# A recurrence with routed experts: the high half taken from the high products alone, row scatters in four parts, a shorter tail list

**Trace summary.** One profiled execution on the slowest core, in us unless ns is written; L12 is line 12 of the kernel. 1 busy time (PEld: TensorE's weight loads), 2 busy tenths in 40 slices (PEclk: granted clock), 3 DMA queues, 4 the chain that ended last, 5 costly groups with the idle time before them and its releaser, 6 DMA issues.

```text
span 1028.3 us, 59198 instructions
## 1 busy us (share of the span) xinstructions
PE 911.7 (89%) x25693; PEld 858.4 (83%) x25693; DVE 455.4 (44%) x2586; ACT 510.1 (50%) x2875; POOL 151.6 (15%) x132
## 2 busy tenths in 40 slices
PE   6767677998999999999999989999989999998795
PEld 4555556998989898899989989898989989897685
DVE  4676765343443444343442434434442434435442
ACT  5676765454544555454453534545553544444343
POOL 0000000011121112111111112111120111112122
PEclk7555555998989999797985879999995989889898
DMA  5666564011110111111110011101110111101111
GB/s 156 171 166 182 166 179 156 25 20 30 17 32 15 28 23 22 24 17 29 19 32 13 15 29 17 32 15 36 17 28 16 17 25 19 26 15 29 24 29 22
DMA packets 35087, 49.68 MB, mean 48 GB/s; under 512 B 5616, under 2 KB 21488, under 8 KB 34800
## 3 DMA queue, kind: packets, MB, share of 16 engines
q1 hardware_dynamic: 26736, 36.26, 12.9%
q0 software_dynamic: 8096, 9.71, 6.2%
HBM read 35.57 MB, written 12.47 MB: 47 GB/s over the span
## 4 chain that ended last, share of the span: by engine, by line
PE 86%; ACT 6%; issue 3%; DVE 2%; another core or an unknown queue 2%; DMA 1%; SPq 0%; POOLq 0%; ACTq 0%; DVEq 0%
PE bank L476 24%; PE bank L543 22%; PE bank L548 17%; PE bank L493 11%; PE bank L502 7%; ACT hi L697 4%; PE bank L451 1%; PE bank L459 1%; PE bank L389 1%; PE bank L420 0%; DMA arena<-w_all 0%; ACT w_hi L690 0%; DVE arena L940 0%; DMA out<-y_sb,place_now 0%
## 5 line engine op out<-in xcount | busy, mean ns | idle before, releaser
L697 ACT ACTIVATE hi<-bank 128x4 f16<-128x4 f32 x1024 | 178.6, 174 | 449.3 <-PE bank L548 422.9
L1006 DVE TENSOR_TENSOR lo<-bank,hi 128x4 f16<-128x4 f32 x1024 | 166.3, 162 | 510.4 <-ACT bank L698 494.2
L543 PE MATMUL bank<-hi,wh_hi 128*128 128x2 f16 x4096 | 259.4, 167 | 85.2 <-ACT hi L697 76.8
L543 PEld LDWEIGHTS bank<-hi,wh_hi 128*128 128x128 f16 x4096 | 216.1, 102 | 126.9 <-ACT hi L697 111.8
L548 PE MATMUL bank<-lo,wh_hi 128*128 128x2 f16 x4096 | 258.6, 167 | 0.0
L543 PE MATMUL bank<-hi,wh_lo 128*128 128x2 f16 x4096 | 246.3, 164 | 0.0
L1167 POOL DMA_INDIRECT out<-y_sb,place_now x82 | 116.1, 1416 | 610.7 <-ACT y_sb L684 428.3
L502 PE MATMUL bank<-wh_hi 128*128 128x256 f16 (+3 forms) x738 | 195.7, 271 | 0.1
L476 PE MATMUL bank<-x_T,w_hi 128*128 128x64 f16 x2944 | 179.9, 197 | 7.8 <-issue 4.9
L543 PEld LDWEIGHTS bank<-hi,wh_lo 128*128 128x128 f16 x4096 | 179.3, 98 | 0.0
L548 PEld LDWEIGHTS bank<-lo,wh_hi 128*128 128x128 f16 x4096 | 176.1, 99 | 0.1
(11 more groups left out here) (147 smaller groups left out, 1207.4 us busy)
## 6 DMA issues: line engine op xcount, KB each, us to landing
arena<-w_all SPq DMA_DIRECT2D x96, 256.0 KB, 2.8
xrow<-expert_rows SPq DMA_DIRECT2D x84, 66.0 KB
early<-xT SPq DMA_DIRECT2D x16, 128.0 KB
out<-y_sb,place_now POOLq DMA_INDIRECT x82, 3.2
expert_rows<-pad SPq DMA_DIRECT2D x1, 528.0 KB, 7.3
expert_rows<-rows,slot POOLq DMA_INDIRECT x32
arena<-wh_in SPq DMA_DIRECT2D x1, 256.0 KB, 3.0
arena<-wx_in SPq DMA_DIRECT2D x1, 256.0 KB, 3.0
```

What stands on the lines that cost most here:

```text
L543: pe.matmul(preact(i, tt)[:, B * m:B * m + B], w[:, k, m * P:(m + 1) * P], hi[:, pi, k, B * pt:B * pt + B], start=False, stop=False, skip_ ...
L697: act.activation(hi[:, i, :, B * tt:B * tt + B], src, ACT.Tanh, scale=1 / SCALE).then_inc(s_hi, 1)
L1006: v.tensor_tensor(lo[:, i, :, B * tt:B * tt + B], h32[:, 4 * (tt % 2):4 * (tt % 2) + 4].rearrange("p (c b) -> p c b", c=2), hi[:, i, :, B ...
```

**Starting point.**

| | before |
|---|---|
| median of 3 runs | 1038.79 us (1030.1, 1038.79, 1059.51) |
| the profiled execution | 1030.1 us, its span 1028.3 us |
| mean granted TensorE clock | 0.835 |
| PE busy / VectorE busy / ScalarE busy | 89% / 44% / 50% |

**Reference program.**

```python
xW = jnp.einsum('ntd,dh->nth', x, Wx) + b          # 2 sequences, 1024 steps, 256 columns
def step(prev_h, xw_t):
    next_h = jnp.tanh(xw_t + prev_h @ Wh)
    return (next_h, next_h)
_, hs = jax.lax.scan(step, h0, jnp.swapaxes(xW, 0, 1))
...
logits = x_flat @ gate_w.T                          # x_flat: the 2048 rows of hs
top_v, top_i = jax.lax.top_k(logits, K)             # K = 2 of E = 8 experts
probs = jax.nn.softmax(top_v.astype(jnp.float32), axis=-1).astype(logits.dtype)
...
def body(acc, ws):
    wge, wue, wde, we = ws
    hidden = jax.nn.silu(x_flat @ wge.T) * (x_flat @ wue.T)   # 1024 columns
    return (acc + we[:, None] * (hidden @ wde.T), None)
...
x = x + _L0_ffn_ref(_L0_cond_ref(x, cond_1024, L0_cond_Wx, L0_cond_Wh, L0_cond_b), L0_ffn_gate_w, L0_ffn_wg, L0_ffn_wu, L0_ffn_wd)
```

**Modification.**

- The tanh that writes `hi` of a step reads the preactivation when only the 8 products of `hi` are in it. TensorE issues these 8 products for the next step ahead of the 4 products of `lo` of this step; the second tanh (`h32`) reads the sum after those 4, and `lo = h32 - hi` stays. The preactivations lie in three PSUM banks in turn, not two, and `h32` moves from PSUM to SBUF. The input projection of a block takes 36 matmuls instead of 24 of fewer columns.
- The rows of a block are scattered in four indirect DMAs of 64 rows, at steps 2, 5, 9 and 12 of a period of 24, not in two of 128 rows at once. The counts of rows are taken four steps behind the last of them.
- The list for the tail holds only the number of the expert pair; a slice of the tail is computed from `taken` and `have` as in the earlier pairs. The first slice of the list is made one pair's work earlier, and TensorE reads the loop ends inside the last fixed pair.
- The filler still goes to 16 units in a step.

```diff
-TURN_ROWS_AT = (2, 3)
-TANH_AT, RANK_AT, COUNT_AT, X_HI_AT = 12, 14, 26, 22
+TURN_ROWS_AT = (3, 4)
+TANH_AT, RANK_AT, X_HI_AT = 12, 14, 22
...
-ADD_AT = (16, 22)
+ADD_AT, SCATTER_AT = (16, 22), (2, 5, 9, 12)
...
-    def scatter_step(blk):
-        return blk * STEPS + TICKS + 1 + late(blk)
+    def scatter_steps(blk):
+        n = blk * STEPS + TICKS + 1 + late(blk)
+        return [m for m in range(n, n + 2 * PERIOD) if (m - START) % PERIOD in SCATTER_AT][:4]
+
+    def count_step(blk):
+        return scatter_steps(blk)[3] + 4
...
+        h32 = sb("h32", [P, 8], F32)
...
-        def preact(i, t):
-            c = i * P + (t // 2) * 4
-            return xw[t % 2][:, c:c + 4]
+        def preact(n):
+            blk, t = divmod(n, STEPS)
+            c = blk % 2 * P + t // 3 * 2 * B
+            return xw[n % 3][:, c:c + 2 * B]
...
-                sp.wait_ge(s_sc, 32 * groups)
+                sp.wait_ge(s_sc, 64 * groups)
...
+            def hi_products(n):
+
+                blk, tt = divmod(n - 1, STEPS)
+                pe.wait_ge(s_hi, n + 1)
+                for w in (wh_hi, wh_lo):
+                    for m in range(2):
+                        for k in range(2):
+                            mm = pe.matmul(preact(n)[:, B * m:B * m + B], w[:, k, m * P:(m + 1) * P],
+                                           hi[:, blk % 2, k, B * tt:B * tt + B], start=False, stop=False,
+                                           skip_group_check=True)
+                mm.then_inc(s_zh, 1)
...
-                pe.wait_ge(s_hi, n + 1)
-                for w in (wh_hi, wh_lo):
-                    for m in range(2):
-                        for k in range(2):
-                            pe.matmul(preact(i, tt)[:, B * m:B * m + B], w[:, k, m * P:(m + 1) * P],
-                                      hi[:, pi, k, B * pt:B * pt + B], start=False, stop=False, skip_group_check=True)
+                if not last and tt in (2, 3, 4):
+                    pe.wait_ge(s_clr, 3 * blk + tt + 2)
+                if n + 1 < T:
+                    hi_products(n + 1)
+                else:
+                    pe.wait_ge(s_hi, T + 1)
                 pe.wait_ge(s_lo, n + 1)
                 for m in range(2):
                     for k in range(2):
-                        mm = pe.matmul(preact(i, tt)[:, B * m:B * m + B], wh_hi[:, k, m * P:(m + 1) * P],
+                        mm = pe.matmul(preact(n)[:, B * m:B * m + B], wh_hi[:, k, m * P:(m + 1) * P],
                                        lo[:, pi, k, B * pt:B * pt + B], start=False, stop=False, skip_group_check=True)
                 mm.then_inc(s_pre, 1)
...
+            to = []
+
+            def load_ends():
+                pe.wait_ge(s_ls, ENDS)
+                to.extend(end_of(pe, j) for j in range(J))
+
             for p in range(NPAIR + 1, DYN):
-                whole_pair(p, p % J)
-            pe.wait_ge(s_ls, ENDS)
-            to = [end_of(pe, j) for j in range(J)]
+                whole_pair(p, p % J, load_ends if p == DYN - 1 else None)
...
+            def hi_of(n):
+
+                blk, tt = divmod(n, STEPS)
+                act.wait_ge(s_zh, n + 1)
+                src = preact(n).rearrange("p (c b) -> p c b", c=2)
+                act.activation(hi[:, blk % 2, :, B * tt:B * tt + B], src, ACT.Tanh, scale=1 / SCALE).then_inc(s_hi, 1)
+
             def step(blk, i, tt):
                 n = blk * STEPS + tt
                 p, o = pair_of(n)
+                if n + 1 < T:
+                    hi_of(n + 1)
                 act.wait_ge(s_pre, n + 1)
-                src = preact(i, tt).rearrange("p (c b) -> p c b", c=2)
-                act.activation(hi[:, i, :, B * tt:B * tt + B], src, ACT.Tanh, scale=1 / SCALE).then_inc(s_hi, 1)
-                act.activation(h32[:, 4 * (tt % 2):4 * (tt % 2) + 4], preact(i, tt), ACT.Tanh,
+                act.activation(h32[:, 4 * (tt % 2):4 * (tt % 2) + 4], preact(n), ACT.Tanh,
                                scale=1 / SCALE).then_inc(s_h32, 1)
...
+            def listed_slice(p):
+
+                j = v.value_load(which[0:1, bass.ds(p - DYN, 1)], min_val=0, max_val=J - 1)
+                whole_slice(p, bass.ds(j * 2, 2))
...
-                    o = v.scalar_tensor_tensor(out=first[:, 1:J + 1, :], in0=before[:].unsqueeze(2).to_broadcast([P, J, 2]),
-                                               scalar=float(R), in1=taken[:].rearrange("p (j s) -> p j s", s=2),
-                                               op0=ALU.mult, op1=ALU.add)
-                elif k in (11, 15):
-                    a = first if k == 11 else have
-                    o = v.tensor_tensor(hop[:], a[:, 1:J + 2, :], a[:, 0:J + 1, :], ALU.subtract)
-                elif k in (12, 16):
-                    o = v.tensor_tensor(tmp4, ge4, hop4, ALU.mult)
-                elif k in (13, 17):
-                    o = v.tensor_reduce((start2 if k == 13 else stop2)[:], tmp4, AX.X, ALU.add)
-                elif k == 14:
-                    o = v.scalar_tensor_tensor(out=start2[:], in0=h2, scalar=float(R), in1=start2[:],
-                                               op0=ALU.mult, op1=ALU.add)
-                elif k == 18:
-                    o = v.scalar_tensor_tensor(out=stop2[:], in0=start2[:], scalar=float(R), in1=stop2[:],
-                                               op0=ALU.add, op1=ALU.min)
+                    o = v.tensor_copy(which[:], pair_at[:])
...
             def list_and_slice(n):
-                if n < 4:
-                    lists(8 + 3 * n, min(11 + 3 * n, LISTED))
-                if n == 4:
-                    listed_slice(DYN, 0)
+                if n == 0:
+                    whole_slice(DYN, slice(0, 2))
+                if n == 1:
+                    lists(8, LISTED)
...
-            def scatter_rows(blk):
-
+            def scatter_rows(blk, n):
+
+                half, k = divmod(n, 2)
                 pool.wait_ge(s_rt, RT * blk)
-                for k in range(2):
-                    pool.indirect_dma_start(rows_dram, bass.IndirectOffsetOnAxis(ap=slot[:, k:k + 1], axis=0),
-                                            rows[:, k, :], None).then_inc(s_sc, 16)
+                pool.indirect_dma_start(rows_dram, bass.IndirectOffsetOnAxis(ap=slot[:, half, k:k + 1], axis=0),
+                                        rows[half * R:(half + 1) * R, k, :], None).then_inc(s_sc, 16)
...
-                if blk and n == scatter_step(blk):
-                    scatter_rows(blk)
+                if blk and n in scatter_steps(blk):
+                    scatter_rows(blk, scatter_steps(blk).index(n))
```

More of the change, by code:

```diff
@@ L66, in build @@
     ROWP = H + PAD
-    RT = 21
+    RT = 22
     NPAIR = (T - START) // PERIOD
@@ L73, in build @@
     BIG = 1.0e6
-    FAR = 4 * E * REGION
+    SEEDS = -(-STEPS // 3) * 2 * B
     assert KC == 2 and B == 2 and HC * R * 2 == 512 and (T - START) % PERIOD == 0 and START > 2 * NCH + PERIOD - 24
@@ L91, in rows_at @@
     def rows_at(blk):
-        return [tt for tt in range(4, STEPS) if not busy_act(blk * STEPS + tt)][:4]
+        return [tt for tt in range(5, STEPS) if not busy_act(blk * STEPS + tt)][:4]
     def late(blk):
-        return max(0, rows_at(blk)[3] + 1 - RANK_AT)
+        return max(1, rows_at(blk)[3] + 1 - RANK_AT)
     def x_hi_at(blk):
         return [tt for tt in range(X_HI_AT, STEPS) if not busy_act(blk * STEPS + tt)][0]
-    def scatter_step(blk):
-        return blk * STEPS + TICKS + 1 + late(blk)
+    def scatter_steps(blk):
[3 more added lines that the diff above has]
+        return scatter_steps(blk)[3] + 4
     def slice_step(p):
@@ L107, in counted @@
         n = slice_step(p)
-        return max(0, sum(blk * STEPS + COUNT_AT < n for blk in range(1, NBLK)))
+        return sum(count_step(blk) < n for blk in range(1, NBLK))
     with ExitStack() as ctx:
@@ L139, in build @@
         b_sb = sb("b_sb", [P, 2], F32)
-        seed_cols = early[:, 4 * H:4 * H + P]
+        seed_cols = early[:, 4 * H:4 * H + SEEDS]
         seed = seed_cols.rearrange("p (t c b) -> p t c b", c=2, b=B)
@@ L159, in build @@
         st = sb("st", [P, 8], F32)
-        slot = sb("slot", [P, 2], I32)
+        slot = sb("slot", [R, 2, 2], I32)
         tok = sb("tok", [P, 1], F32)
@@ L166, in build @@
         trash = sb("trash", [P, 1], F32)
-        have = sb("have", [P, J + 2, 2], F32)
-        have_now = have[:, 1:J + 1, :].rearrange("p j s -> p (j s)")
+        have = sb("have", [P, E], F32)
         taken = sb("taken", [P, E], F32)
@@ L178, in build @@
         row_now = sb("row_now", [1, 2], I32)
-        thr = sb("thr", [P, TOK // R], F32)
         tri4 = sb("tri4", [P, J, J], F32)
-        hcol = sb("hcol", [P, WL], F32)
-        need = sb("need", [P, E], F32)
+        hcol = sb("hcol", [1, WL], F32)
+        need = sb("need", [P, E], I32)
         nh = sb("nh", [P, J, 2], F32)
         nj = sb("nj", [P, J], F32)
[L187 to L194, removed]
+        upto = sb("upto", [P, J], F32)
```

(129 more changed lines are left out.)

3 lines of the change are left out of this document (removed).

**Outcome.** Slower: a run takes 7.9% more time than it did.

The changed kernel takes 1114.49 us in the median of 12 runs (1099.11 to 1138.22), against 1031.48 us in the median of 12 runs of the kernel before. The ratio is 1.079, with a 95% interval of 1.071 to 1.087: slower by 8%, where 950 us had been forecast. The profiled execution took 1116.49 us, its span is 1114.7 us; its mean granted clock is 0.748, where the other eleven runs have 0.723 to 0.770, and the one profiled before has 0.835. A ratio here compares only the faster executions of each kernel (those within 1.5% of its fastest), so it can differ by a per cent from the ratio of the medians.

A forecast was written before the change was run, and what follows sets the result against it. Bounds: the recurrence chain for 203 steps, then TensorE with stalls at scatters, then a tail waiting for slices. 1038.8 - 15 - 50 - 17 - 7 gives about 950 us, 8 times in 10 between 918 and 988 us.

The forecast's parts named there:

- four smaller scatters, kept away from the adds: Recurrence from 173 to 930 us: spreading the scatters leaves short stalls and removes most clock drops, gaining 50 of 72 us.
- The 72 us that it missed in the stretch before: Kernel before, 821 steps from 173 to 930 us: 757 us taken against 685 us undisturbed; the excess was laid to scatters.
- a stand of 3 us into each of 13 blocks: Recurrence from 173 us: ScalarE stands still about 3 us per block around the second scatter and the add behind it.
- slow case: Each 64-row scatter stops ScalarE 3.2 us; four per block in 13 blocks add 125 us, about 1125 us; slower: 0.03.
- The loop of the early stage: First 203 steps (173 us), bound by the recurrence chain: 0.79 us a step falls to 0.72, gaining about 15 us.
- The 17 us for a shorter step in the stretch: From 173 to 930 us: high halves ready a step early cut 0.834 to about 0.81 us a step, 15 to 20 us.
- The pauses at the adds: ScalarE's pauses at adds, 173 to 930 us: partly hidden by early high halves, within the 15 to 20 us gain.
- The tail's short list: Tail, TensorE busy 4.06 of 10 us waiting for a slice: short list and earlier slice give about 7 us.

**Why the prediction was wrong.**

**The main cause of the loss.** The change cuts the two scatters of a block into four but makes nothing wait for the steps at which they stand in the program. In 9 of 13 blocks GpSimd issues all four 1.2 us apart, mostly right behind an add, and while it issues, ScalarE hardly gets on. A row of an add and four scatters cost 5.4 us, the earlier rows of two scatters 1.9 us, with an add behind them 3.3 us. Behind 10 of the 17 rows TensorE, which had run dry, was granted 1.2 GHz for 10 to 50 us: 260 undisturbed steps of the recurrence at half clock against 100. With the two scatters put back and all else of the change kept, the kernel took 1025.3 us (ratio 1.001); with the four scatters as the only change it took 1094.3 us (ratio 1.069), against 1.079 for the whole change. With a wait that holds each of the four back to its step it took 985.5 us (ratio 0.962), and the clock of the stretch was 0.95 instead of 0.77. The reordered recurrence has a share in the loss, though only together with rows of scatters: the 820 steps with the experts' work between them took 757 us before, 760 with the new recurrence and two scatters in a row, 799 with the old recurrence and four scatters, and 841 with both (one trace each).

**The step that failed.** The forecast took "four smaller scatters, kept away from the adds" from the step numbers in the program, and booked 50 us as a gain. A step number in the instruction stream of an engine is an order and no time. GpSimd had the whole period to spare and ran ahead to the last thing that it truly waited for, the row slots or the add. In place of the gain came 68 us more at half clock and 36 us more of stands. Whether a wait on the step's progress stands ahead of the issue could have been read from the diff.

**What the forecast had right in it.** That the stands of ScalarE come from the scatters, that TensorE runs dry and the clock falls behind them, and that spreading them out brings most of it back: with two scatters of 128 rows, each held to its own step, the kernel took 959.5 us (ratio 0.928), near the 950 forecast for a spread that the change did not make. The 72 us that it missed in the stretch before are there as 30 us of stands at scatters and 41 us at half clock. But it read a stand of 3 us into each of 13 blocks from a single one: two scatters with an add behind them stand in 4 blocks, and the other 9 rows cost 1.9 us each.

**Why its slow case came near the measured time.** The way that it named for a slower end, that four scatters stop ScalarE for four times as long as one group did, at 1125 us, had 3 chances in 100. In that way each scatter would have cost 3.2 us by itself; the runs show 0.6 us alone, and 5.4 us for four in a row with an add. The time came near by luck, by another split: 36 us of stands and 68 us of half clock.

**The smaller terms.** The loop of the early stage was worked out as 0.72 us and measured 0.73, but 15 us of gain became 7; with two scatters back in place the stage gained 12 us, so the two rows of four scatters in it, in place of rows of two, cost the difference. The 17 us for a shorter step in the stretch did come where the clock was full, but not in the way forecast. Over 24 steps with two adds, no scatter and no step at half clock, the mean is 20.1 us before, 19.7 after and 19.6 with the two scatters put back. That is the undisturbed step, 0.76 us instead of 0.78. The pauses at the adds were not hidden: a lone add cost 0.7 us before and as much in the kernel with the two scatters back. The clock then took the gain away again: with the two scatters put back 156 undisturbed steps stand at half clock, before 100, and the whole stretch took 760 us, before 757. The tail's short list saved 8.5 us in that kernel, forecast 7. In the changed kernel the tail got 9 us longer, for later counts left one more pair to it, 10.3 us; what makes up the rest was not taken apart, but its four scatters in a row stand there too. That later counts change how many rows a slice finds was not thought of.

**What stays open.** Which resource an issue on GpSimd takes from the other engines wasn't found. At a lone add it isn't the moving of the data: the stand ends with the issue, and the packets come behind it (below). Also open is why the granted clock is lower with the new recurrence at equal scatters: 0.75 to 0.82 against 0.81 to 0.87 with two in a row, and 0.72 to 0.77 against 0.77 to 0.82 with four. With scatters held back to their steps the new recurrence was granted 0.87 to 0.91, so it isn't slow by itself.

**What to carry to other kernels.**

The place of an instruction in an engine's stream spreads nothing: an engine with time to spare runs ahead to its next real wait, so a burst is spread only by a wait on the progress of what it is to be interleaved with. Before many small DMAs take the place of a few, look at what one issue costs by its own duration: here the half took 0.92 us and the whole 1.00. And price a stand of the feeding engine twice, by its own length and by the stretch at the lower clock that follows it, which here was nearly twice as dear (68 against 36 us).

**What the runs showed of the hardware.**

While GpSimd issues an indirect DMA, ScalarE's next step is late, though no data moves yet. One lone add of the kernel before, in GpSimd's and ScalarE's timelines:

```profile
405.14 1.40 POOL L1167 DMA_INDIRECT out<-y_sb,place_now  x1 [14.71 <-ACT y_sb L684]
...
405.37 0.17 ACT L697 ACTIVATE hi<-bank 128x4 f16<-128x4 f32 x1 [0.54 <-PE bank L548]
...
406.70 0.17 ACT L697 ACTIVATE hi<-bank 128x4 f16<-128x4 f32 x1 [0.79 <-PE bank L548]
```

A step of 0.78 us took 1.33 us, and the next one began 0.16 us behind the end of the issue. The view of the DMA between 405.2 and 406.6 us has

```profile
DMA packets 0, 0.00 MB, mean 0 GB/s; under 512 B 0, under 2 KB 0, under 8 KB 0
```

and its 80 packets follow between 406.6 and 408.6 us, while the steps run on. The Trainium skill ("Perfetto Trace Analysis", DMA Instruction — SWDGE (GPSIMD)) says that the profiled end of such an instruction is where the last descriptor is generated and not where the data has moved; this trace agrees.

TensorE is held too, and without any semaphore. In the tail of the changed kernel an add and four scatters are issued from 1015.78 us on and another add up to 1023.93 us. TensorE is inside a row of 24 matmuls that follow each other with no wait in the program between them, here from 1019.34 to 1021.93 us (start us, us, engine, line, operation, idle before it). The end of it:

```profile
1019.70 0.19 PE L492 MATMUL bank<-x_T,w_hi 128*128 128x64 f16 x1
1020.28 0.19 PE L492 MATMUL bank<-x_T,w_hi 128*128 128x64 f16 x1 [0.39 <-issue]
1020.31 0.20 PE L492 MATMUL bank<-x_T,w_lo 128*128 128x64 f16 x1
1021.01 0.22 PE L492 MATMUL bank<-x_T,w_hi 128*128 128x64 f16 x2 [0.51 <-issue]
1021.07 0.19 PE L492 MATMUL bank<-x_T,w_lo 128*128 128x64 f16 x1
1021.10 0.22 PE L492 MATMUL bank<-x_T,w_hi 128*128 128x64 f16 x2
1021.78 0.23 PE L492 MATMUL bank<-x_T,w_lo 128*128 128x64 f16 x1 [0.46 <-issue]
1021.82 0.29 PE L492 MATMUL bank<-x_T,w_hi 128*128 128x64 f16 x2
1021.93 0.24 PE L492 MATMUL bank<-x_T,w_lo 128*128 128x64 f16 x1
```

The first 13 start within 0.4 us, and then come bursts of two, five and four, with 0.6 to 0.8 us from one to the next, where TensorE otherwise starts one in 0.03 us and would be through in 0.7 us. The Trainium skill ("Trainium Architecture — The Big Picture", What this means for kernel authors) states that the engines are independent and that one doesn't block another unless a semaphore stands between them. These rows don't agree: with issues on GpSimd in a row, engines that wait for nothing of it are slowed down. That it is the supply of instructions that falls short would fit the word "issue" in these rows, but no run here shows it.
